# Four result buffers for the expert tiles of an attention and mixture-of-experts kernel

**Profile.** One profiled execution on the slowest core, in us unless ns is written; L12 is line 12 of the kernel. 1 busy time (PEld: TensorE's weight loads), 2 busy tenths in 40 slices (PEclk: granted clock), 3 DMA queues, 4 the chain that ended last, 5 costly groups with the idle time before them and its releaser, 6 DMA issues.

```text
span 471.4 us, 8677 instructions
## 1 busy us (share of the span) xinstructions
PE 448.6 (95%) x2412; PEld 322.2 (68%) x2412; DVE 282.5 (60%) x920; ACT 229.9 (49%) x551; POOL 253.8 (54%) x328
## 2 busy tenths in 40 slices
PE   8999999999999999889999999899889999979997
PEld 3545555554555454435888799799789999858885
DVE  3689997888789763387523644344333444149674
ACT  5467766667767643643023355454445656312220
POOL 2456665565556435607777198778567400077740
PEclk9899999999999988999999999999999999989999
DMA  6355555555553221115995778889777642268962
GB/s 218 92 198 181 174 184 157 157 183 204 178 170 118 106 74 40 70 48 185 344 356 203 272 265 273 312 298 315 262 255 257 215 162 96 90 192 274 293 223 89
DMA packets 41452, 91.74 MB, mean 195 GB/s; under 512 B 5056, under 2 KB 5184, under 8 KB 41408
## 3 DMA queue, kind: packets, MB, share of 16 engines
q1 hardware_dynamic: 33984, 61.83, 38.1%
q0 software_dynamic: 7424, 29.37, 18.8%
HBM read 49.76 MB, written 41.42 MB: 193 GB/s over the span
## 4 chain that ended last, share of the span: by engine, by line
PE 55%; DMA 13%; DVE 10%; ACT 8%; POOL 7%; issue 6%; DVEq 0%; ACTq 0%; POOLq 0%
PE bank L520 26%; DMA y_rows<-xg_sb 10%; PE bank L568 6%; POOL x_slots L1342 6%; ACT arena L860 3%; PE bank L532 3%; DVE bank L1055 3%; PE bank L744 3%; PE bank L646 2%; PE bank L644 2%; DVE arena L1014 2%; PE bank L667 2%; PE bank L540 2%; DMA x_slots<-spare,pos_i 2%; PE bank L578 2%
## 5 line engine op out<-in xcount | busy, mean ns | idle before, releaser
L520 PE MATMUL bank<-ring,xgT_hi 128*128 x376 | 69.6, 283 | 0.5 <-DVE xgT_lo L1123 0.5
L520 PEld LDWEIGHTS bank<-ring,xgT_hi 128*128 128x128 f32 x376 | 61.2, 190 | 4.7 <-issue 0.9
L520 PE MATMUL bank<-ring,xgT_lo 128*128 x188 | 53.2, 283 | 0.0
L1123 DVE TENSOR_TENSOR xgT_lo<-bank,xgT_hi 128x512 fp32r<-128x512 f32 x47 | 32.4, 691 | 28.8 <-ACT xgT_hi L922 25.3
L938 ACT COPY xg_sb<-bank 128x512 f32<-128x512 f32 x47 | 27.9, 594 | 33.2 <-DMA y_rows<-xg_sb 27.4
L1213 DVE TENSOR_TENSOR act_both<-bank,silu_sb 128x128 f32<-128x128 f32 x47 | 13.6, 290 | 48.7 <-ACT silu_sb L927 48.7
L520 PE MATMUL bank<-tokens_hi,shgu_hi 128*128 128x512 f32 x96 | 38.2, 398 | 2.8 <-DVE sh_act L1000 2.8
L1369 POOL DMA_INDIRECT x2T<-y_rows,pos_i x16 | 16.4, 1025 | 43.1 <-DMA y_rows<-xg_sb 38.5
L520 PE MATMUL bank<-tokens_hi,shgu_lo 128*128 128x512 f32 x96 | 37.9, 394 | 0.0
L520 PE MATMUL bank<-x2T_lo,shgu_hi 128*128 128x512 f32 x96 | 37.8, 394 | 0.0
L520 PEld LDWEIGHTS bank<-ring,xgT_lo 128*128 128x128 f32 x188 | 35.7, 190 | 0.0
(11 more groups left out here) (180 smaller groups left out, 1138.4 us busy)
## 6 DMA issues: line engine op xcount, KB each, us to landing
x_slots<-x2T SPq DMA_DIRECT2D x47, 256.0 KB, 3.3
y_rows<-xg_sb SPq DMA_DIRECT2D x47, 256.0 KB, 3.8
x2T<-x_slots SPq DMA_DIRECT2D x39, 256.0 KB, 4.4
x2T<-w_experts POOLq DMA_DIRECT2D x8, 768.0 KB, 6.2
spare<-w_experts POOLq DMA_DIRECT2D x8, 768.0 KB, 7.0
resid<-x SPq DMA_DIRECT2D x16, 256.0 KB, 2.8
arena<-ctx SPq DMA_DIRECT2D x16, 256.0 KB, 2.9
x_rows<-arena SPq DMA_DIRECT2D x16, 256.0 KB, 2.0
```

The source lines that it names most:

```text
L520: last = mm(ps, a[i], b[k], start=start and n == 0, stop=stop and n == len(terms) - 1)
L1123: tt(dst, src, hi.bitcast(F32), ALU.subtract).then_inc(done, 1)
```

**Old kernel.**

| what | value |
|---|---|
| time, median of 3 runs | 466.98 us (465.71 to 470.55) |
| span of the profiled execution (its own time is not listed apart) | 471.4 us |
| TensorE matmul, busy | 448.6 us, 95% |
| TensorE weight load, busy | 322.2 us, 68% |
| VectorE, busy | 282.5 us, 60% |
| GpSimd, busy | 253.8 us, 54% |
| ScalarE, busy | 229.9 us, 49% |
| stores to `y_rows` in the chain that ended last | 10% of the span |
| DMA traffic | 91.74 MB, mean 195 GB/s |

**Reference program.**

```python
# x2: 2048 tokens x 512, after the second layer norm
gu_s = x2 @ shared_w_gate_up.T                   # shared layer, 2 x 512 wide
g_s, u_s = jnp.split(gu_s, 2, axis=-1)
shared_out = jax.nn.silu(g_s) * u_s @ shared_w_down.T
probs = jax.nn.softmax(x2 @ gate_w.T, axis=-1)
topk_vals, topk_idx = jax.lax.top_k(probs, 2)
topk_vals = topk_vals / jnp.sum(topk_vals, axis=-1, keepdims=True)
combine = jnp.sum(jax.nn.one_hot(topk_idx, 16) * topk_vals[..., None], axis=1)
gu = jnp.einsum('th,eih->eti', x2, w_gate_up)    # 16 experts, 2 x 128 wide
g, u = jnp.split(gu, 2, axis=-1)
out_e = jnp.einsum('eti,ehi->eth', jax.nn.silu(g) * u, w_down)
out = x + jnp.einsum('eth,te->th', out_e, combine) + shared_out
```

**Change tried.** The results of the expert tiles rotate through four buffers instead of two, each with its own semaphore. The two new ones lie in `const_sb`, over constants that are read only by the attention and by the routing. For that, the constants that are read later (`identity` and those behind it) move behind them, and 13 columns of zeros are put after the first three columns, so that the large constants begin at column 16.

```diff
+YO = 4
...
 CONSTANTS = [
-    ("minus_half", 1), ("eps", 1), ("minus_one", 1),
+    ("minus_half", 1), ("eps", 1), ("minus_one", 1), ("aligned", 13),
     ("first", P), ("rest", P), ("context", 2 * P),
-    ("corr", L), ("out_first", L), ("out_rest", P),
-    ("identity", P), ("earlier", P), ("ones", P), ("count", P), ("tile_edge", E),
+    ("corr", L), ("out_first", L), ("out_rest", P), ("earlier", P), ("ones", P),
+    ("identity", P), ("count", P), ("tile_edge", E),
     ("router", E),
 ]
-EARLY = 3 + 4 * P
+SMALL = 16
+EARLY = SMALL + 4 * P
...
-        "minus_one": np.full((P, 1), -1.0),
+        "minus_one": np.full((P, 1), -1.0), "aligned": np.zeros((P, 13)),
...
-        lag_columns = const_sb[:, 3:3 + 2 * P]
+        lag_columns = const_sb[:, SMALL:SMALL + 2 * P]
...
         y_out = [xg_sb[:, i * D:(i + 1) * D] for i in range(2)]
+        y_out += [const_sb[:, SMALL + i * D:SMALL + (i + 1) * D] for i in range(2)]
...
-        y_stored = [sem("y_stored0"), sem("y_stored1")]
+        y_stored = [sem(f"y_stored{i}") for i in range(YO)]
...
             def store_y(j):
                 sp.wait_ge(y_ready, j + 1)
-                sp.dma_start(y_rows[j * P:(j + 1) * P, :], y_out[j % 2]).then_inc(y_stored[j % 2], 16)
+                sp.dma_start(y_rows[j * P:(j + 1) * P, :], y_out[j % YO]).then_inc(y_stored[j % YO], 16)
...
             def copy_y(j):
                 act.wait_ge(expert_tiles, j + 2)
-                wait(act, y_stored[j % 2], 16 * (j // 2))
-                copy(y_out[j % 2], ps_y[j % 2][:, :]).then_inc(y_ready, 1)
+                wait(act, y_stored[j % YO], 16 * (j // YO))
+                copy(y_out[j % YO], ps_y[j % 2][:, :]).then_inc(y_ready, 1)
...
-            pool.wait_ge(y_stored[0], 16 * ((SLOT_TILES + 1) // 2))
-            pool.wait_ge(y_stored[1], 16 * (SLOT_TILES // 2))
+            for i in range(YO):
+                pool.wait_ge(y_stored[i], 16 * ((SLOT_TILES - i + YO - 1) // YO))
```

More of the change, by code:

```diff
@@ L259, in build @@
         y_out = [xg_sb[:, i * D:(i + 1) * D] for i in range(2)]
+        y_out += [const_sb[:, SMALL + i * D:SMALL + (i + 1) * D] for i in range(2)]
+        assert SMALL + 2 * D == sum(w for n, w in CONSTANTS[:[n for n, _ in CONSTANTS].index("identity")]) and len(y_out) == YO
         xgT_halves = [[half[:, i * D:(i + 1) * D] for half in (xgT_hi, xgT_lo)] for i in range(2)]
```

**Effect.** Change in run time: -0.59%.

With four buffers the kernel takes 463.59 us (461.85 to 465.62), against 466.43 us (463.21 to 470.55) for the kernel before, medians of 12 executions each. The ratio is 0.9941, with a 95% interval of 0.9914 to 0.9968: 2.8 us faster by the medians, 1.5 to 4.0 us by the interval. That is a gain, but a smaller one than the 6 us of the prediction. Executions more than 1.5% above the fastest of their kernel count as slow and are left out of every ratio of the experiments.

A forecast was written before the change was run, and what follows sets the result against it. The prediction took TensorE to set the pace of the expert tiles, held up at times by ScalarE's store waits. It summed 467.0 - 6 = 461.0 us, with 458.0 to 465.5 us in 8 of 10 cases.

The forecast's parts named there:

- The mechanism: Expert tiles, 277 to 402 us: ScalarE's result copies wait for stores, 27.4 us in 12 waits, holding up TensorE; nearly all go.
- What they cost TensorE ... 6.9 us together: Expert tiles, 277 to 376 us: by matmuls against the undisturbed pace, store waits cost TensorE 6.9 us.
- I take 6: Expert tiles: of the 6.9 us lost by TensorE, 6 us were expected back, giving 461.0 us.
- The discount: Expert tiles: not all 6.9 us return, as DMA share is 0.76 to 0.90 and faster TensorE asks for loads sooner.
- The way to the slower side: Expert stretch, DMA share 0.90: more stores in flight delay loads, TensorE loses some 4 us net, about 471 us; slower 0.07.
- The forecast that the constants' new order is worth nothing: Constants in `const_sb`: reordering and aligning them was worth nothing visible in the profile rows.
- The chances: Whole kernel time: faster by over 1% 0.67, within 1% 0.26, slower by over 1% 0.07.

**Why the gain was half of the predicted one.**

**The main cause of the outcome** is the removal of ScalarE's waits for the stores of the experts' results. With four buffers and the constants left in their old order the kernel took 463.63 us against 467.89 us on the same chip, ratio 0.9922 (0.9883 to 0.9962), a gain no smaller than that of the whole change (0.9941, 0.9914 to 0.9968); with the constants in the new order and two buffers it took 466.73 us, ratio 0.9988 (0.9951 to 1.0025), nothing that can be told from the kernel before. With copies that never wait, and stores that read an untouched tile instead, it took 463.58 us (4 executions): four buffers already remove all the waits that there are.

**The mechanism was forecast rightly.** The prediction said that a copy stands in front of a store that has not landed, that ScalarE's next SiLU and casts, and TensorE's transpose of the activations with them, wait behind it, and that four buffers take nearly all of these waits away. In the trace after, all 12 store waits (27.4 us in the first profile) are gone. The timing of the stores says why two buffers are too few and four enough. The views of the tensor `y_rows` list the time from a store's issue to its landing, for stores issued in 276 to 350 us; first the kernel before (25 stores), then the kernel after (27):

```profile
DMA to landing us min/median/max: 2.4/5.1/7.0
```

```profile
DMA to landing us min/median/max: 3.8/5.7/7.2
```

With two buffers a store has two tiles less one copy, 2 x 2.67 - 0.59 = 4.8 us, before the next copy wants its buffer; the median store needs more. With four it has 4 x 2.67 - 0.59 = 10.1 us, more than the slowest. By the same sum three buffers would give 7.4 us, just over the slowest of 7.2; no run tried three. In the first profile of the kernel before, GpSimd starts the last load of weights at 356.73 us, and the last wait for a store ends at 364.43 us. The five stores issued in 365 to 376 us, while the loads of tiles go on, land like this:

```profile
DMA to landing us min/median/max: 2.0/2.2/2.6
```

The Trainium skill says in "DMA: Bandwidth & Descriptors", section "Issuing engines are not separate DMA queues", that transfers started by different engines run on the same 16 DMA engines and interleave. The trace agrees: the weights are issued by GpSimd and the stores by SyncE, and a store takes 5.1 us at the median beside the weights and 2.2 us without them.

**The step that failed is a size: "What they cost TensorE ... 6.9 us together", of which "I take 6".** The prediction counted the matmuls that TensorE issued in two stretches against its undisturbed pace. For the execution in the profile that was, if anything, low: counted as one stretch, 277 to 346 us holds 473 matmuls and not the 478 added up from three, which makes the sum 7.6 us, and from its first to its last result copy that execution took 132.44 us where traces without store waits took 124.9 us, again 7.6 us lost. But it was not a usual execution. In three other traces with two buffers the copies lost 3.7 to 4.4 us: two of the same kernel, with 128.83 and 129.30 us, and one with only the constants changed, with 128.55 us. The timed gain is 2.8 us, 1.5 to 4.0 by its interval, and the 4.0 us that these three lost on average lie at the upper end of that; the buffers alone gave 3.6 us, 1.8 to 5.5 by the interval. So the 461.0 us were 2.6 us too low, and 463.59 us came, inside the range of 458.0 to 465.5.

The sign was there beforehand. The profiled span was 471.4 us, while the three timed executions took 465.71 to 470.55 us. The time of an execution lies 1.8 us above its span (463.43 to 461.6 after, 468.3 to 466.5 in a second trace of before), so the first profile, estimated from that, belongs to an execution of 473.2 us: 6 us over the median from which the 6 us were then taken off, above all 12 timed executions of the result. In the experiments the slowest of 25 executions of the kernel before had the same span, 471.4 us, and took 473.21 us. Two things made it long. Its store waits were worse, which cost 3.1 to 3.6 us more in the copies than in the two later traces of the same kernel. And TensorE's granted clock fell ahead of the experts. Busy time by stretch, 170 to 180 us (PE, PEld, DVE, ACT, POOL, clock, DMA share, GB/s), first in that execution, then in the second trace of the same kernel:

```profile
170.00:180.00 10.00, 9.15 (x36) 4.63 (x35) 4.43 (x23) 4.35 (x14) 3.45 (x4) 0.69 0.07 27
```

```profile
170.00:180.00 10.00, 8.96 (x43) 4.90 (x42) 6.10 (x31) 5.52 (x16) 3.08 (x6) 1.00 0.07 27
```

A mean of 0.69 is the lower level (1.2 GHz, half of 2.4) for part of the stretch: the clock is 0.50 from 174 to 180 us. In the 10 us ahead of it TensorE was busy for 9.82 us at a clock of 1.00 in both executions. At 0.69, 36 matmuls instead of 43 stand in these 10 us. From the router's product that starts at 171.20 us in the first profile to the one that starts at 197.24 us it is 26.04 us; in the other six traces, with the clock at 1.00 throughout, it is 23.46 to 23.48 us. That is 2.6 us lost, and as the first profile was 0.7 us ahead of the trace after until then (171.20 against 171.90 us), 1.9 us are left: the 1.8 us by which the change seemed to win ahead of the experts, too (first result copy at 276.65 against 274.80 us). Without the change, but with the clock at 1.00 there, the second trace of before has that copy at 274.86 us.

**Why one execution can lose so much more than the next:** a store wait is not lost one for one. Up to about 2 us of it are hidden, while TensorE still has matmuls to do that need nothing new from ScalarE: in six intervals read from two traces of before, in rows of copies that each waited, waits of 2.2 to 3.7 us cost 0.4 to 1.5 us. Added up over all store waits of a trace, the part over 2.0 us comes to 7.0, 3.7 and 4.2 us in the three traces of the kernel before, which lost 7.6, 4.0 and 4.4 us; in the one with only the constants changed it is 2.3 of 3.7 us, so the 2 us are a rough price. So 27.4 us of waits cost 7.6 us, and 21.3 us cost 4.0: a fifth less of wait is about half of the loss. A little more wait, once past the slack, is much more time.

**The discount was taken for a reason that did not come about.** The prediction took 6 of the 6.9 us because the DMA was busy and a faster TensorE asks for tiles and weights sooner. The DMA share did rise in 277 to 346 us, from 0.84 to 0.93, and the loads of tiles into `x2T` land in 5.2 us instead of 4.4 at the median. TensorE is not held up by it: result copies follow each other in 2.67 us there but for three steps of 2.8 to 3.2 us, 511 matmuls instead of 473 fall into these 69 us, counted as one stretch, and the waits ahead of the activations' transpose came to 0.3 us. That the discount of 0.9 us moved the forecast towards the result was luck. The way to the slower side, loads held up by more stores in flight, did not open. The forecast that the constants' new order is worth nothing held: with that alone the ratio was 0.9988 (0.9951 to 1.0025). The chances were off with the size: over 1% had 0.67, and 0.6% came.

**What stays open**: why the stores fell worse in the first execution of before than in the later ones, and why the clock fell in it. No run set either on purpose. Open, too, is whether the change loses a part of the 4.0 us again behind the last copy. There TensorE stands still for 2.4 to 3.0 us in all seven traces while the results are gathered. In five of them its clock falls around the end of that to the lower level (0.50 to 0.53 from 412 to 414 us in the three without store waits), and 62.3 to 62.8 us pass from the last copy to the end; in the other two, both with two buffers, it stays at 1.00, and 60.6 and 60.9 us pass. Seven traces do not tell whether fewer store waits make that more frequent.

**What to carry to other kernels.**

Before a loss is read from a profile, compare its span with the timed executions: this one lay above all of them, and what it showed was a bad execution, not the usual one. A wait that repeats is best priced by the interval of the engine that sets the pace, with and without it, in more than one execution, since only the part over the slack (here about 2 us of each wait) costs time. A buffer count can be estimated by one division: the landing time of the slowest store under load, and the copy, by the time of a tile (here (7.2 + 0.59) / 2.67, or 2.9).

**What was not expected of the hardware.**

The same program gave spans of the expert copies of 128.8, 129.3 and 132.4 us, and a stretch with TensorE's clock at 0.69 in one execution where others have 1.00. And the DMA engines went from a share of 0.84 to 0.93 (277 to 346 us, 286 to 310 GB/s) while the median store lands only 0.6 us later (5.7 instead of 5.1 us); with the buffers alone, at a share of 0.95, it landed in 4.8 us.
